# The downward products of the first block's network moved one slot later in TensorE's order

## What was changed

TensorE issues `down(0)` in slot PRO + 6 in place of PRO + 5, ahead of `up2`; `down(1)` behind `up3`, in the same slot as before; and `down(2)` in slot PRO + 7, ahead of `down(3)`. No instruction is added or removed, and the other engines' orders stay as they are.

```diff
                 for m in range(4):
                     if m == 2:
                         yield PRO + 6
+                        down(0)
                     if used("A", f"up{m}", i):
                         pe.wait_ge(*vacant("A", f"up{m}", i))
                     b = bank("A", f"up{m}")
                     mm(b[:, :], w("w1", m * P, m * P + P), xn[:, :], start=True, stop=True)\
                         .then_inc(full("A", f"up{m}"), 1)
-                    if m > 0:
-                        down(m - 1)
+                    if m == 3:
+                        down(1)
                 yield PRO + 7
+                down(2)
                 down(3)
```

## The program it belongs to

```python
def _L0_ffn_ref(x, router_w, w1, b1, w2, b2):
    xt = x.reshape(-1, H)                                    # H = 128
    router_probs = jax.nn.softmax(jnp.matmul(xt, router_w), axis=-1)
    top_k_probs, top_k_indices = jax.lax.top_k(router_probs, TOP_K)
    top_k_probs = top_k_probs / jnp.sum(top_k_probs, axis=-1, keepdims=True)
    ...
    expert_out = jnp.matmul(jax.nn.gelu(jnp.matmul(xt, w1) + b1), w2) + b2   # 128 -> 512 -> 128
    out = expert_out * jnp.sum(combine, axis=-1, keepdims=True)
```

## Baseline

| | |
|---|---|
| Time, median of 3 runs (lowest to highest) | 4362.87 us (4354.2 to 4364.49) |
| The profiled execution: its time, and its span | 4366.42 us, 4364.5 us |
| TensorE busy (matmuls), share of the span | 3328.3 us, 76% |
| VectorE busy | 2494.5 us, 57% |
| ScalarE busy | 2565.4 us, 59% |
| GpSimd busy | 1724.6 us, 40% |
| Mean granted TensorE clock, share of full speed | 0.896 |

### One profiled run, no edit

The page is one execution under the profiler, slowest core; times in us unless marked ns, Lnnn a source line. Parts: engine busy times, 40 slices in busy tenths (PEclk is TensorE's granted clock), DMA queues, the critical chain, the costliest instruction groups (busy, mean ns, idle before and its releaser), DMA issues. The chain is left out here.

```text
span 4364.5 us, 57448 instructions
## 1 busy us (share of the span) xinstructions
PE 3328.3 (76%) x17248; PEld 1943.8 (45%) x17248; DVE 2494.5 (57%) x4239; ACT 2565.4 (59%) x5843; POOL 1724.6 (40%) x1428
## 2 busy tenths in 40 slices
PE   4677778777777777778777787777777777777777
PEld 2344444444444454444444444444444444444443
DVE  5655655656566564665546556565555656565433
ACT  4465556565656655556555665656656565565554
POOL 2353442535334353343534425354243533435332
PEclk9799899998989899898898989889899898989998
DMA  2000000000000000000000000000000000000000
GB/s 79 3 1 1 5 1 6 1 1 6 1 6 1 1 6 1 6 1 6 1 1 6 1 6 1 1 6 1 6 1 1 6 1 6 1 1 3 1 3 3
DMA packets 18387, 20.57 MB, mean 5 GB/s; under 512 B 768, under 2 KB 17152, under 8 KB 17792
## 3 DMA queue, kind: packets, MB, share of 16 engines
q1 hardware_dynamic: 18048, 16.44, 1.1%
HBM read 12.24 MB, written 4.19 MB: 4 GB/s over the span
## 5 line engine op out<-in xcount | busy, mean ns | idle before, releaser
L1446 POOL TENSOR_TENSOR hc<-hst,Cs 128x512 f32<-128x512 f32 x512 | 654.9, 1279 | 1212.4 <-DVE hst L1216 1134.7
L1216 DVE TENSOR_TENSOR_SCAN hst<-dA,bank 128x512 f32<-128x512 f32 x512 | 624.9, 1221 | 330.8 <-ACT dA L906 154.2
L560 PE MATMUL bank<-W,xs 128*128 128x512 f32 x960 | 524.9, 692 | 41.6 <-DVE tmp L1357 39.2
L912 ACT COPY Cs<-bank 128x512 f32<-128x512 f32 x512 | 298.4, 583 | 295.6 <-PE bank L543 266.8
L543 PE MATMUL bank<-parts,sel 96*128 96x512 bf16 x1024 | 360.7, 426 | 135.6 <-ACT Cs L912 60.6
L1505 POOL TENSOR_TENSOR oT<-tmp 128x512 f32<-128x512 f32 x256 | 324.5, 1268 | 331.8 <-DVE tmp L1357 183.9
L1208 DVE TENSOR_TENSOR bank<-u,bank 128x512 f32<-128x512 f32 x512 | 351.4, 686 | 181.1 <-PE bank L543 180.1
L1520 POOL TENSOR_TENSOR Pm<-Pm,rinv 128x512 f32<-128x512 f32 x256 | 271.1, 1059 | 436.2 <-DVE rinv L1370 415.5
L1042 ACT ACTIVATE Pm<-bank,mx 128x128 f32<-128x128 f32 x1024 | 363.5, 372 | 109.0 <-DVE mx L1377 109.0
L906 ACT ACTIVATE dA<-delta,neg_a 128x512 f32<-128x512 f32 x512 | 371.0, 725 | 48.2 <-DVE hst L1216 47.3
L528 PE MATMUL bank<-C,hc 128*128 128x128 f32 x2048 | 358.0, 305 | 36.2 <-POOL hc L1446 36.2
(11 more groups left out here) (223 smaller groups left out, 6122.5 us busy)
## 6 DMA issues: line engine op xcount, KB each, us to landing
W<-wpack SPq DMA_DIRECT2D x1, 4498.0 KB, 13.5
x_tok<-x SPq DMA_DIRECT2D x16, 256.0 KB, 2.9
out<-xa SPq DMA_DIRECT2D x16, 256.0 KB, 2.2
rot<-tables SPq DMA_DIRECT2D x2, 512.0 KB, 16.2
wc_f<-taps SPq DMA_DIRECT2D x1, 1024.0 KB, 19.2
C<-cpack SPq DMA_DIRECT2D x1, 721.0 KB, 14.8
Pm<-mask SPq DMA_DIRECT2D x1, 320.0 KB, 15.1
tmp<-rowpack SPq DMA_DIRECT2D x1, 256.0 KB, 17.1
```

What stands on the lines that cost most here:

```text
L560: mm(b[:, :], weights, rhs, start=True, stop=True).then_inc(full(ring, job), 1)
L912: nc.scalar.copy(Cs[:, k % 2, :], b[:, :]).then_inc(sem("a_Cs"), 1)
L1216: v.tensor_tensor_scan(o, a, b, 0.0, ALU.mult, ALU.add).then_inc(sem("a_h"), 1)
L1446: g_.tensor_tensor(hc[:, k % 2, :], hst[:, k % 2, :], Cs[:, k % 2, :], ALU.mult)\
```

## Forecast, written ahead of the run

The prediction took TensorE and ScalarE to take turns around the change, with TensorE idle for the first Gelu. Moving the pair there saves 14 times 1.15 us or 16 us: 4362.9 less 16 is 4347 us, range 4337 to 4362.

## On the chip

Run time stayed within half a per cent, down by 0.33%.

| | before | changed |
|---|---|---|
| Median | 4362.02 us (20 runs, 4354.2 to 4374.24) | 4347.13 us (20 runs, 4340.6 to 4356.07) |
| Ratio to before, 95% interval | 1 | 0.9967 (0.996 to 0.9975) |
| Profiled execution: its time, and its span | 4366.42 us, 4364.5 us | 4348.14 us, 4346.1 us |
| Mean granted TensorE clock | 0.896 | 0.900 |

A forecast was written before the change was run, and what follows sets the result against it.

The forecast's parts named there:

- the wait recurs in each batch and is longer than the work put into it: TensorE before the first downward product: waits 3.33 us for the first Gelu, 54.9 us over 16 batches; the pair takes 1.15.
- the pair is worth 1.15 us: Attention pair ahead of the first downward product: fills idle TensorE time, so the third upward product starts about 1.15 us earlier.
- the later products add no wait: Last two downward products, behind the next attention pair: ScalarE should have both Gelus ready, so no wait is added.
- the fourth product would end 1.15 us earlier in each of 14 batches: End of the downward products: the fourth ends about 1.15 us earlier in batches 2 to 15, 16 us in all.
- nothing behind the pair would give this back: Work after the network: attention output product and what follows move along, so none of the 1.15 us per batch is lost.
- VectorE's gate product, which was to start earlier: VectorE's gate product waited 1.17 us for ScalarE, just room for the gain of about 1.15 us.
- The danger that was named: Downward stretch: TensorE falls to half speed, some 5 us in 5 of 14 batches, about 4372 us; chance of slower 0.08.
- The total of 16 us: Whole kernel: 14 batches times 1.15 us; the first two batches gain nothing; 4362.9 less 16 is 4347 us.

## Looking back

### Why the prediction was right in its total, and which step of it missed

The kernel is 15 us faster because TensorE no longer makes an attention pair (four transposes and a weighing whose inputs are ready) wait behind the first downward product, which stands for the first Gelu. The pair now runs in that idle time, and at full clock the network ends 1.25 us earlier per batch. Moving the first downward product alone behind this pair gives the whole gain (ratio 0.9973, interval 0.9961 to 0.9985); moving only the later downward products gives none (0.9998). With extra products put into TensorE's wait in both kernels, after which the clock stays at full speed, the time from ScalarE's load of the Gelu's table to the router transposes behind the network is 9.79 us per batch in the old order and 8.54 us in the new one, and 14 batches of that are 17.5 us. How these 17.5 us become 15 is not shown term by term. Point by point:

- That the wait recurs in each batch and is longer than the work put into it: right. TensorE's wait fell from 3.33 to 2.34 us in the late batch that was read in both kernels, with the pair ahead of it, and in the batches with the longer kind of wait from 4.26 to 3.21 us.
- That the pair is worth 1.15 us: right at full clock, where it is 1.25.
- That the later products add no wait: right at full speed. The fourth Gelu does now wait for the second downward product, 2.16 us in the batch read at half speed, but the two orders of the later products reach the router transposes after the same 10.24 us.
- That the fourth product would end 1.15 us earlier in each of 14 batches, and that nothing behind the pair would give this back: this step missed. In the first pair of traces the stretch from the Gelu's table load to the router transposes shrank by 0.26 us, over two pairs by 0.60 us, 8 us in all. What takes the difference is the clock. In the changed kernel it falls to 1.2 GHz some 0.9 to 1.4 us after TensorE resumes, in 14 and 13 of 14 batches, for some 3.4 us of dense work, and costs 1.70 us each time (10.24 less 8.54). The kernel before was not free of it, as the forecast had silently assumed by reading one undisturbed batch: it had 6 and 9 of 14 batches at half speed, 1.6 to 2.2 us each. So in the late batch that was read VectorE's gate product, which was to start earlier, starts 12.02 us behind the table load (3874.03 less 3862.01) where it was 11.58 (3888.31 less 3876.73).
- The danger that was named, half speed in 5 of 14 batches at some 5 us each, was the right mechanism with wrong sizes. It came in nearly all batches at 1.70 us, and against a kernel that already paid it in about half of them.
- The total of 16 us: it was met (15 us), but not by the sum that was written down, and that it came within 1 us is in part luck. At the network alone some 8 us are seen. Together with the last 16 us ahead of the table load, where TensorE's stretch at half speed mostly lasts 6.8 us in place of 10.2 once the pair is moved, each batch is 1.36 us shorter over two traces of each kernel; about 0.5 us of that is given back in the rest of the batch, and 0.85 us from load to load, 11 us over 13 batches, remain. The rest lies ahead of the third batch's load and behind the last one. Which half-speed stretches belong to the change and which to chance is open, as the stretch ahead of the load alone varies by 0.65 us between two executions of one kernel.
- What else is open: the two kernels with the wait filled differ by 38 us in place of 17.5, and filling the wait of the old order alone gained nothing (0.9999) although its network became 0.71 us per batch shorter than in the trace before. In its trace, which is of its slowest execution, the rest of the batch was at half speed for 47.0 us, where it was 43.6 before. So a gain at the network does not pass to the total one for one, and the 15 us cannot be read off the network.

The Trainium skill, TensorE: Matmul & The Clock Gate, Part 1, says that "the default state is throttled, and activity releases the throttle". The traces agree as far as they go: with extra products in the wait of the changed kernel and nothing else changed, 14 of 14 half-speed stretches behind it went away. The same page, section HAM oscillation, describes a loop in which a wait at each step lets the clock fall, so that every step starts cold. The changed kernel shows something near it, a fall behind the same wait in 27 of 28 batches, with waits of 2.3 to 3.2 us. But its work does not start cold: in the batch read TensorE resumes at full clock (1.00 for 1.3 us), and the fall comes after that.

### What to carry to other kernels

Work that is ready should not stand behind a wait in an engine's queue; a first estimate of what such a move is worth is the smaller of the wait and the work, here 1.15 us of 3.33, and 1.25 was measured at full clock. Read the granted clock in that stretch for every batch and not for one, before the sum is made: a shorter wait can still end in a half-speed stretch that costs more than the move gains (1.70 against 1.25 us); it did not cost the gain here because the kernel before already paid as much in about half of its batches. Where an engine's wait can't be removed, harmless products in it can be worth a try: here they took 29 us off the changed kernel, and nothing off the kernel before.

### What the runs showed of the hardware that was not expected

- The length of TensorE's wait does not tell by itself what the clock will do. Over two traces each, waits of 2.3 to 3.2 us in the changed kernel came with half speed behind the load in 27 of 28 batches. In the kernel before, waits of 3.33 to 3.39 us did so in 4 of 17, one of 3.64 us did, and those of 4.26 us did in 10 of 10.
- Two extra products per batch, 1.72 us of TensorE work in a wait, made the changed kernel 0.7% faster (4347.13 to 4318.26 us); three in the wait of the kernel before made no difference (0.9999).
- The 14 batches of the changed kernel show the same 10.24 us to within 0.01 us, and the times from load to load cluster near 263 and 266 us (262.62, 263.09, 263.02, 262.82, 266.21 for the first five).
